# Mixture-of-experts stage of a four-layer kernel: expert features interleaved so that one spread of the gate weights serves every chunk

### What does this kernel compute?

```python
scores = softmax(x @ gate_w.T)
topk_w, topk_ids = top_k(scores, 6)
topk_w = topk_w / (topk_w.sum(-1, keepdims=True) + 1e-20)
combine = einsum('tk,tke->te', topk_w, one_hot(topk_ids, 16))
out = 0
for e in range(16):                       # lax.scan
    g, u = split(x @ w13[e].T)
    out = out + combine[:, e, None] * ((silu(g) * u) @ w2[e].T)
out = out + swiglu(x, sw13, sw2)          # the shared expert
x = x + tanh(g_ffn[0]) * out              # x in front was layer-normed
```

### Which lines change?

The feature order of the expert weights is changed on the host. The shared expert's first 256 features come first (chunks 0 and 1, pair 0), then the experts' features interleaved: each of the next 22 chunks holds 8 features of each of the 16 experts (rows 8e to 8e+7 belong to expert e); the shared expert's last 96 features are the last chunk (pair 12). So the pattern of gate weights over the 128 partitions is the same in all expert chunks. TensorE makes it once per row, `spread()`, one 128x256 matmul into bank 4 behind pair 2's gate matmuls; ScalarE copies it to the SBUF tile WB behind pair 2's tanh; VectorE multiplies pairs 1 to 11 by WB, broadcast over the pair's two chunks, and waits for WB at pair 1. Pairs 0 and 12 need no gate weights: their second operation gives (gated * 0.5) * up straight into H. A new semaphore `h_ready` tells TensorE that H of an expert pair is there. Banks 4 and 5 lose their other fills, sel_e shrinks from 128x3168 to 128x128.

```diff
@@ -36,6 +36,8 @@
 CH0 = -(-F0 // P)
 PAIRS0 = -(-CH0 // 2)
 SLICE0 = 4 * 2 * P
+ROWS0 = P // E0
+SHARED0 = (0, PAIRS0 - 1)
 PART = E0 + 1
 H1 = 704
 CH1 = -(-H1 // P)
@@ -59,7 +61,7 @@
 
 PHASES = ["moe", "latent", "ternary", "late"]
 FILLS = {
-    "moe": {0: 7, 1: 6, 2: 7, 3: 6, 4: 7, 5: 6, 6: 1},
+    "moe": {0: 7, 1: 6, 2: 7, 3: 6, 4: 1, 6: 1},
 }
 
 
@@ -307,7 +309,8 @@
         W_u = sb("W_u", [P, 2, F0])
         W_d = sb("W_d", [P, CH0, D])
         W_r = sb("W_r", [P, 2, E0])
-        sel_e = sb("sel_e", [P, F0], BF16)
+        sel_e = sb("sel_e", [P, P], BF16)
+        WB = sb("WB", [P, S])
         tanh_g = sb("tanh_g", [P, 2, 512])
         mlp_tmp = sb("mlp_tmp", [P, 4 * 512])
         gated, hidden = mlp_tmp[:, 0:512], mlp_tmp[:, 512:1024]
@@ -463,7 +466,7 @@
         graph_added = sem("graph_added")
         mv_ready, rstd_ready, xn_ready = sem("mv_ready"), sem("rstd_ready"), sem("xn_ready")
         nmax_ready, comb_ready = sem("nmax_ready"), sem("comb_ready")
-        tanh_ready, h_used = sem("tanh_ready"), sem("h_used")
+        tanh_ready, h_ready, h_used = sem("tanh_ready"), sem("h_ready"), sem("h_used")
         kv_ready = sem("kv_ready")
         row_max, probs_scaled = sem("row_max"), sem("probs_scaled")
         late_max, queries_ready, pads_set = sem("late_max"), sem("queries_ready"), sem("pads_set")
@@ -771,6 +774,9 @@
                             .then_inc(tanh_ready, 1)
                     if c == 1:
                         evacuate("moe", "combine", b, 0, (CT[p][:, :], PS[:, 7, 0:P].bitcast(BF16)))
+                    if c == 2:
+                        act.wait_ge(filled[4], fill("moe", 4, b, 0))
+                        act.activation(WB[:, :], PS[:, 4, 0:S], ACT.Copy).then_inc(drained[4], 1)
                     if b + 1 < NB:
                         if c == 2:
                             edge_gates(b + 1)
@@ -1175,15 +1181,22 @@
                                              ALU.add, ALU.mult).then_inc(drained[g], 1)
                     dve.wait_ge(drained[g], fill("moe", g, b, c // 2))
                     dve.wait_ge(filled[2 + g], fill("moe", 2 + g, b, c // 2))
-                    dve.tensor_tensor(hidden[0:m, 0:n], gated[0:m, 0:n], PS[0:m, 2 + g, 0:n], ALU.mult) \
-                        .then_inc(drained[2 + g], 1)
-                    dve.wait_ge(drained[2 + g], fill("moe", 2 + g, b, c // 2))
-                    dve.wait_ge(filled[4 + g], fill("moe", 4 + g, b, c // 2))
-
-                    if c >= 2:
-                        dve.wait_ge(h_used, b * (PAIRS0 - 1) + c - 1)
-                    dve.tensor_tensor(H[0:m, g, :, :].rearrange("p a s -> p (a s)")[:, 0:n], hidden[0:m, 0:n],
-                                      PS[0:m, 4 + g, 0:n], ALU.mult).then_inc(drained[4 + g], 1)
+                    h = H[0:m, g, :, :].rearrange("p a s -> p (a s)")[:, 0:n]
+                    if c in SHARED0:
+                        if c >= 2:
+                            dve.wait_ge(h_used, b * (PAIRS0 - 1) + c - 1)
+                        dve.scalar_tensor_tensor(h, gated[0:m, 0:n], 0.5, PS[0:m, 2 + g, 0:n],
+                                                 ALU.mult, ALU.mult).then_inc(drained[2 + g], 1)
+                        dve.wait_ge(drained[2 + g], fill("moe", 2 + g, b, c // 2))
+                    else:
+                        dve.tensor_tensor(hidden, gated, PS[:, 2 + g, :], ALU.mult).then_inc(drained[2 + g], 1)
+                        dve.wait_ge(drained[2 + g], fill("moe", 2 + g, b, c // 2))
+                        if c == 1:
+                            dve.wait_ge(drained[4], fill("moe", 4, b, 0))
+                        else:
+                            dve.wait_ge(h_used, b * (PAIRS0 - 1) + c - 1)
+                        dve.tensor_tensor(H[:, g, :, :], hidden.rearrange("p (a s) -> p a s", a=2),
+                                          WB[:, :].unsqueeze(1).to_broadcast([P, 2, S]), ALU.mult).then_inc(h_ready, 1)
                     if b + 1 < NB:
 
                         if c == 0:
@@ -1584,21 +1597,23 @@
                                 last = mm(PS[0:m, k, e * S:(e + 1) * S], w[:, d, f0:f0 + m], XT[p][:, d, :],
                                           start=d == 0, stop=d == 1)
                         last.then_inc(filled[k], 1)
-
-                def weights(c):
-
-                    k = 4 + c % 2
-                    free("moe", k, b, c // 2)
-                    if b == 0 and c == 0:
+                        if first == 0 and c == 2:
+                            spread()
+
+                def spread():
+
+                    bank, value = fill_at("moe", "combine", b)
+                    pe.wait_ge(drained[bank], value)
+                    free("moe", 4, b, 0)
+                    if b == 0:
                         pe.wait_ge(sel_loaded, 16)
-                    for f, e, f0, m in chunks(c):
-                        last = mm(PS[0:m, k, e * S:(e + 1) * S], sel_e[:, f0:f0 + m], CT[p][:, :],
-                                  start=True, stop=True)
-                    last.then_inc(filled[k], 1)
+                    mm(PS[:, 4, 0:S], sel_e[:, :], CT[p][:, :], start=True, stop=True).then_inc(filled[4], 1)
 
                 def down(c):
-                    k = 4 + c % 2
-                    pe.wait_ge(drained[k], fill("moe", k, b, c // 2))
+                    if c in SHARED0:
+                        pe.wait_ge(drained[2 + c % 2], fill("moe", 2 + c % 2, b, c // 2))
+                    else:
+                        pe.wait_ge(h_ready, b * (PAIRS0 - 2) + c)
                     if c == 0:
                         pe.wait_ge(down_loaded, 16 * 2)
                         free("moe", 6, b, 0)
@@ -1624,10 +1639,6 @@
                         for i in range(2):
                             last = pe.transpose(turned_w[:, i * P:(i + 1) * P], C3[:, i, :], identb[:, :])
                         last.then_inc(filled[7], 1)
-                        bank, value = fill_at("moe", "combine", b)
-                        pe.wait_ge(drained[bank], value)
-                    if c >= 1:
-                        weights(c - 1)
                     if c >= 2:
                         down(c - 2)
                     if steps:
@@ -1642,7 +1653,6 @@
                             .then_inc(filled[bank], 1)
                     if c == TURN_AT:
                         turn(after_moe(b), fill_at("moe", "turn", b)[1] - 1)
-                weights(PAIRS0 - 1)
                 down(PAIRS0 - 2)
                 down(PAIRS0 - 1)
 
@@ -2061,14 +2071,19 @@
     arrays["wqk0"] = np.stack([g["L0_xattn_Wq"].T, g["L0_xattn_Wk"].T], axis=1)
 
 
+    def interleaved(experts, shared):
+
+        rows = experts.reshape(E0, I0 // ROWS0, ROWS0, D).transpose(1, 0, 2, 3).reshape(-1, D)
+        return np.concatenate([shared[:2 * P], rows, shared[2 * P:]])
+
     w13, sw13 = g["L0_ffn_w13"], g["L0_ffn_sw13"]
-    arrays["w_g0"] = chunked(np.concatenate([w13[:, :I0].reshape(-1, D), sw13[:2 * I0]]).T)
-    arrays["w_u0"] = chunked(np.concatenate([w13[:, I0:].reshape(-1, D), sw13[2 * I0:]]).T)
-    arrays["w_d0"] = np.concatenate([g["L0_ffn_w2"].transpose(0, 2, 1).reshape(-1, D), g["L0_ffn_sw2"].T])
+    arrays["w_g0"] = chunked(interleaved(w13[:, :I0], sw13[:2 * I0]).T)
+    arrays["w_u0"] = chunked(interleaved(w13[:, I0:], sw13[2 * I0:]).T)
+    arrays["w_d0"] = interleaved(g["L0_ffn_w2"].transpose(0, 2, 1), g["L0_ffn_sw2"].T)
     arrays["w_r0"] = chunked(g["L0_ffn_gate_w"].T)
-    sel = np.zeros((P, F0), f32)
-    for f in range(F0):
-        sel[min(f // I0, E0):3 * PART:PART, f] = 1.0
+    sel = np.zeros((P, P), f32)
+    for row in range(P):
+        sel[row // ROWS0:3 * PART:PART, row] = 1.0
     arrays["sel_e"] = sel.astype(ml_dtypes.bfloat16)
 
 
```

### What does the profiler show before the change?

The page is one execution under the profiler, slowest core; times in us unless marked ns, Lnnn a source line. Parts: engine busy times, 40 slices in busy tenths (PEclk is TensorE's granted clock), DMA queues, the critical chain, the costliest instruction groups (busy, mean ns, idle before and its releaser), DMA issues.

```text
span 826.9 us, 13605 instructions
## 1 busy us (share of the span) xinstructions
PE 785.8 (95%) x5086; PEld 607.9 (74%) x5086; DVE 504.7 (61%) x1187; ACT 357.5 (43%) x1175; POOL 155.0 (19%) x160
## 2 busy tenths in 40 slices
PE   6899999999999999989999789999999999999984
PEld 3678888888888888866767556787667776777663
DVE  5656555965886564555656764333777856756763
ACT  2121112101111101366767466222888867767751
POOL 0000021000000000000002990223244332332110
PEclk9989999999999999999999899999999999999998
DMA  8945100000002000320000000000000000000000
GB/s 248 337 152 200 34 0 1 1 1 1 0 1 105 1 1 0 130 66 1 1 1 2 1 1 1 1 2 1 2 1 2 1 2 2 2 1 2 14 15 25
DMA packets 16177, 28.06 MB, mean 34 GB/s; under 512 B 3648, under 2 KB 11824, under 8 KB 15856
## 3 DMA queue, kind: packets, MB, share of 16 engines
q1 hardware_dynamic: 16112, 27.19, 10.1%
HBM read 26.13 MB, written 1.05 MB: 33 GB/s over the span
## 4 chain that ended last, share of the span: by engine, by line
PE 84%; DVE 7%; ACT 6%; issue 2%; POOL 1%; DMA 0%; POOLq 0%; SPq 0%; ACTq 0%; DVEq 0%
PE PS L1584 21%; PE PS L1608 10%; PE PS L1820 6%; PE PS L1844 5%; PE PS L1752 4%; PE PS L1676 3%; PE PS L1870 3%; ACT arena L827 3%; PE PS L1767 3%; PE PS L1692 2%; PE PS L1720 2%; PE PS L1708 2%; PE PS L1735 2%; PE PS L1933 2%; DVE arena L1246 2%
## 5 line engine op out<-in xcount | busy, mean ns | idle before, releaser
L710 ACT ACTIVATE arena<-PS 128x256 f32<-128x256 f32 (+3 forms) x192 | 103.2, 561 | 77.6 <-PE PS L1676 37.4
L562 POOL TENSOR_TENSOR RS<-MV,eps 128x2 f32<-128x2 f32 x32 | 6.3, 196 | 578.5 <-DVE MV L1017 517.5
L897 ACT ACTIVATE arena<-PS,W_d 128x256 f32<-128x256 f32 (+1 forms) x256 | 111.2, 453 | 6.6 <-DVE W_d L1291 6.0
L770 ACT ACTIVATE tanh_g<-PS 128x512 f32<-128x512 f32 x48 | 28.7, 599 | 180.8 <-PE PS L1584 180.8
L1584 PE MATMUL PS<-XT,W_g 128*128 128x256 f32 (+1 forms) x400 | 97.4, 386 | 0.0
L1584 PE MATMUL PS<-XT,W_u 128*128 128x256 f32 (+1 forms) x400 | 95.4, 381 | 0.0
L1608 PE MATMUL PS<-W_d,mlp_tmp 128*128 128x256 f32 (+1 forms) x400 | 94.1, 379 | 0.0
L1185 DVE TENSOR_TENSOR mlp_tmp<-mlp_tmp,PS 128x512 f32<-128x512 f32 (+1 forms) x52 | 34.7, 667 | 82.7 <-PE PS L1595 82.2
L1584 PEld LDWEIGHTS PS<-XT,W_u 128*128 128x128 f32 (+1 forms) x400 | 76.1, 190 | 11.0
L1584 PEld LDWEIGHTS PS<-XT,W_g 128*128 128x128 f32 (+1 forms) x400 | 75.2, 192 | 10.7 <-issue 0.8
L1608 PEld LDWEIGHTS PS<-W_d,mlp_tmp 128*128 128x128 f32 (+1 forms) x400 | 72.2, 190 | 8.7
(11 more groups left out here) (213 smaller groups left out, 1377.1 us busy)
## 6 DMA issues: line engine op xcount, KB each, us to landing
W_d<-in_w_d SPq DMA_DIRECT2D x1, 3072.0 KB, 10.5
arena<-in_wq SPq DMA_DIRECT2D x4, 512.0 KB, 7.2
arena<-in_wo1T SPq DMA_DIRECT2D x4, 512.0 KB, 9.0
W_g<-in_w_g SPq DMA_DIRECT2D x2, 1024.0 KB, 12.3
W_u<-in_w_u SPq DMA_DIRECT2D x2, 1024.0 KB, 14.2
arena<-in_wkq1T SPq DMA_DIRECT2D x4, 384.0 KB, 8.2
mlp_w<-in_w SPq DMA_DIRECT2D x1, 1408.0 KB, 6.0
W_g<-in_w_g SPq DMA_DIRECT2D x1, 1120.0 KB, 8.7
```

Source lines behind the costliest of these rows:

```text
L710: last = act.activation(dst, src, ACT.Copy)
L897: last = act.activation(PL[:, n % 2, k * S:k * S + w], PS[:, bank + x, i * S:i * S + w], ACT.Exp, bias=NML[:, n % 2, k:k + 1], accum_out=D ...
```

### How fast was the old version?

| | us |
|---|---|
| median of 3 runs | 828.22 |
| lowest and highest | 827.05, 830.11 |
| the profiled execution | 828.94 |
| its span, first to last instruction | 826.9 |

### Faster or slower?

The edit saved 1.6% of the run time.

The changed kernel takes 815.04 us in the median of four runs (814.58 to 815.40), beside 829.16 us for the kernel before on the same chip. The ratio estimated from the runs is 0.9835, with a 95% interval of 0.9809 to 0.9861; the quotient of the two medians is 0.9830. The forecast for the median was 815.5. The profiled execution took 815.37 us with a span of 813.3, that is 13.57 us less than the profiled execution of before (828.94); the forecast's sum for that difference was 12.9.

The account below looks back on a forecast made before the run. TensorE's full instruction list in the expert stage bounds the kernel. Removed spread matmuls (10.5 us net) and the covered wait for CT (2.4 us) give 12.9 us, so a median of 815.5 us, range 812 to 821.

Parts of the forecast that it names:

- What bounds it: Expert stage: lasts as long as TensorE's instruction list, busy 69.52 of 70.00 us; VectorE's 82.2 us of waiting costs nothing.
- The spread matmuls: TensorE, expert stage: 100 removed at 0.109 us each, 10.9 us, less four added, 0.4 us; net 10.5 us gained.
- The wait for CT: TensorE at each row's start: 0.54 to 0.65 us, hidden behind pair 2's gate group; gain 2.4 us (2.2 to 2.6).
- The time of WB: ScalarE's copy of the spread result, once per row: ready 3.0 us after the transposes start.
- The third multiply: VectorE, reading WB instead of PSUM: taken as 0.69 us, far end 0.69 + 2.83 us.
- VectorE's margins: Gate banks TensorE wants back: VectorE early by 2.2 us for pair 7 and 1.7 us after pair 9's first operation.
- The sel_e load: DMA load ahead of W_d, shrunk from 792 KB to 32 KB: worth 0 to 0.8 us, taken as 0.
- The sum: Whole kernel: 10.5 + 2.4 = 12.9 us gained, profiled execution 828.94 to 816.0, median 815.5 us.
- A: Rival, expert stage: VectorE overshoots its margins by 2 us in three rows, TensorE stalls 6 us; 821.5 us, chance 0.10.
- D: Rival, row start: only the matmuls go, the wait for CT stays, moved; 817.7 us, chance 0.05.
- B: Rival: another wait, say first-row loads or the latent stage, takes the freed time; 825 to 829 us, chance 0.04.
- C: Rival: third multiply's two SBUF inputs, held by GpSimd, make VectorE the bound; 862 us at 2.83 us excess, chance 0.03.

Follow-up runs that it names:

- e1: Changed kernel with the spread, and so TensorE's wait for CT's copy, put straight behind the transposes again; 817.98 us, ratio 0.9862.
- e2: Kernel before with only the wait for CT and pair 0's spreads moved behind pair 2's gate group; 826.02 us, ratio 0.9969.
- e3: Changed kernel with two unread spread matmuls per pair put back in pairs 2 to 12, 22 per row; 824.38 us, ratio 0.9950.
- e4: Changed kernel without WB: third multiply reads the one spread from PSUM, ScalarE's copy gone; 814.22 us, ratio 0.9821.
- e6: Kernel without WB (third multiply reads PSUM) plus 24 extra GpSimd multiplies in row 1 and again in row 2; 815.57 us, ratio 0.9815.
- e7: Changed kernel with the third multiply done twice in pairs 1 to 11, once into a scratch tile; 818.86 us, ratio 0.9861.
- e5: Changed kernel, with WB, plus 24 extra GpSimd multiplies in row 1 and again in row 2; 819.99 us, ratio 0.9877.
- e0: The changed kernel itself, run again unaltered as the measure for runs on the same chip; 813.79 us, ratio 0.9801.

### Why was the prediction right, point by point?

- **What bounds it.** TensorE's list in the expert stage: it holds. The row lengths follow every matmul and wait put in or taken out (e1, e2, e3), and 82.2 us of VectorE's waiting were worth nothing, as read: e3 puts the matmuls back without these waits, and the time comes back with them.
- **The spread matmuls**, 10.5 us net, from 0.109 each: e3 measures 0.1105 in the plain rows, 2.65 per row, as forecast. In the first row the same 24 gave back 2.31, since a down group straight behind a fold takes longer; the forecast took that row like the others. The four rows make 10.3.
- **The wait for CT**, 2.4 us, from 0.6 per row: e1 and e2 measure 0.595, so 2.4. The cover was said to be more than a microsecond longer than needed; it is 1.2 us longer.
- **The time of WB**: worked out as 3.0 us behind the transposes; the multiply starts at 3.07.
- **The third multiply** at 0.69 us, from the row of the PSUM form and against a range up to 3.5: median 0.692, longest 0.993. The PSUM form takes 0.687 (e4 and e6), so the operand's place costs 5 ns when GpSimd is still.
- **VectorE's margins**: worked out as 2.2 us at pair 7's gate bank and 1.7 at pair 11's. e7 gives 2.0 for the first, and e5 shows the stall at that very group. The timelines of row 1 in the profile after, around both places:

```profile
160.50 0.69 DVE L1180 SCALAR_TENSOR_TENSOR mlp_tmp<-tanh_g,PS 128x512 f32<-128x512 f32 x1
...
163.39 1.89 PE L1597 MATMUL PS<-XT,W_g 128*128 128x256 f32 x8
...
178.93 0.60 PE L1540 MATMUL PS<-ident,mlp_w 128*128 128x128 f32 x4
...
182.17 0.66 DVE L1180 SCALAR_TENSOR_TENSOR mlp_tmp<-tanh_g,PS 128x512 f32<-128x512 f32 x1
...
184.55 1.89 PE L1597 MATMUL PS<-XT,W_g 128*128 128x256 f32 x8
```

  Pair 5's first operation ends at 161.19 and pair 7's gate group starts at 163.39, 2.2 us later. Pair 9's ends at 182.83 and pair 11's gate group starts at 184.55, 1.7 us later. Behind the graph's transposes both came 0.4 us later than worked out (3.9 for 3.5, 5.6 for 5.18), since their own 0.43 us (178.93 to the next gate group at 179.36) had been left out of both; the difference was right.
- **The sel_e load** at nothing: no gain of it is seen, the first router even starts 0.17 us later than before, and the 0.8 us of issue gap from which the upper bound was taken are there after as well (L1597, two gaps, 0.8 us).
- **The sum**: 12.9 us for the profiled execution, 12.97 in the expert stage, 13.57 in the whole. That the stage comes within 0.1 us is in part luck: 12.64 repeat from run to run, and 0.33 are the half-clock stretch at the start of the first row. The other 0.6 (0.77 gained behind the stage, less 0.17 lost ahead of it) need not be the change's either: e2, which keeps every matmul, is 0.5 us shorter than before behind the stage too (483.5 for 484.1). Most of them lie in the latent stage, which the forecast expected "otherwise the same", 0.45 around one wait for XN there: from the start of its operations to the matmuls behind them it was 9.50 us (453.20 to 462.70) and is 9.05 (440.31 to 449.36). The timelines of TensorE, first before, then after:

```profile
460.41 1.12 PE L1664 MATMUL PS<-ident,XN 128*128 128x128 f32 x4 [3.63 <-DVE XN L1025]
```

```profile
447.52 0.66 PE L1674 MATMUL PS<-ident,XN 128*128 128x128 f32 x4 [3.63 <-DVE XN L1031]
```

  Both idle stretches are 3.63 us, and the four transposes behind them take 1.12 and 0.66 us, the difference. The mean granted clock around them was 0.81 before and 0.94 after. Why the clock stood differently was not tried.

Of the rivals, A (VectorE late) and D (the wait stays) are excluded by the timelines, B by the stages that took nothing back. C's mechanism is real, as the third multiplies of e5 and e6 show, and it reaches TensorE once the 2 us are used up; it did not decide because GpSimd is nearly still in these rows, which was the reason given against it. Its condition was put too high, though. It spread the excess over a whole row of VectorE's time (1.5 us for each of 11 multiplies). The bank that pair 7 waits for asks for less: in row 1 of e5, 1.56 us on four multiplies (0.39 each) together with 2.6 us on the normalising and the graph norm, which the forecast of C left out, were enough for 2 us of stall.

### What carries over to other kernels?

Where one engine's list is full, count its instructions and its waits from start to start, and leave the long waits of the other engines aside: here 96 matmuls of about 0.11 us and four waits of 0.6 us made 12.6 of the 13.6 us, and nothing shows that the remaining microsecond was the change's. A wait for a short copy is best put behind a piece of work that doesn't need it; that alone was worth 2.4 us. Before an operand is moved from PSUM to SBUF, look at what GpSimd does at that time, and work out how late the vector engine may be from the first buffer that is wanted back, not from its busy share of the stage.

### What did the runs show of the hardware?

- VectorE and GpSimd held each other up over SBUF operands: under GpSimd's load a 128x512 multiply with two SBUF inputs took up to 1.54 us instead of 0.69, with one PSUM input 0.69 throughout, and the load itself ran at 1.37 us per multiply beside the first form and 1.29 beside the second. The source line of e5:

```profile
L1211 DVE TENSOR_TENSOR mlp_tmp<-mlp_tmp,WB x44: 691/693/1544, 57.7 to 328.3; 128x512 f32<-128x512 f32 x44
```

- An operand broadcast over two chunks cost nothing that shows: 0.692 us from SBUF and 0.687 from PSUM for 512 elements, as for a plain operand in the earlier trace rows.
- The record of the granted clock did not always tell the clock. Windows from 44 to 48 us (columns as in the earlier trace rows), first of e4, then of e0:

```profile
44.00:48.00 4.00, 4.00 (x13) 3.37 (x13) 1.98 (x14) 0.62 (x4) 0.00 (x0) 1.00 1.01 378
```

```profile
44.00:48.00 4.00, 4.00 (x21) 3.56 (x21) 2.53 (x18) 1.22 (x5) 0.00 (x0) 1.00 1.02 377
```

  Both say 1.00, but e4 gets through 13 matmuls in these 4 us and e0 through 21, and e4's first gate group takes 3.74 us. Before has the same 13 under a record of 0.50. So the length of the matmuls says more of the clock than its record does.
